# GpSimd's first weight splits move behind VectorE's first modulation

### What is the reference?

```python
def _ada_ln(x, t, W, b):
    emb = t @ W + b
    scale, shift = jnp.split(emb, 2, axis=-1)
    mu = x.mean(-1, keepdims=True)
    var = ((x - mu) ** 2).mean(-1, keepdims=True)
    xn = (x - mu) * jax.lax.rsqrt(var + EPS)
    return xn * (1.0 + scale) + shift
...
h = _ada_ln(x, t, n1_w, n1_b)
x = _attn(h, h, q1, k1, v1, o1_w, o1_b, H) + x
h = _ada_ln(x, t, n2_w, n2_b)
x = _attn(h, context, q2, k2, v2, o2_w, o2_b, H) + x
h = _ada_ln(x, t, n3_w, n3_b)
x = _ff(h, ff_w1, ff_b1, ff_w2, ff_b2) + x
```

### What does the change do?

GpSimd waits, before its first split, until VectorE has finished both modulated halves. The low part of `qk0_0a` goes to VectorE, between its two modulated halves, and the rounding of `v0_0` to ScalarE, between its two. The eight tables are issued after two further chunks (`v0_1` and `qk0_1`).

```diff
@@ chunks
         add_chunk(f"qk0_0{'ab'[part]}", a["w_qk0"][0, :, at], [t[:, at] for t in qk_or_ff],
-                  rounds="act")
-    add_v(0, 0)
+                  rounds="act", rests=("dve", "pool")[part])
+    add_v(0, 0, rounds="act")
     add_v(0, 1)
@@ sync
-            if c.index == SLOTS:
+            if c.index == SLOTS + 2:
 
                 for dst, name in TABLES:
@@ gpsimd
         norm_std(1)
-        do_split("qk0_0a", "qk0_0b", "v0_0", "v0_1")
+        pool.wait_ge(h_dve, 8)
+        do_split("qk0_0b", "v0_0", "v0_1")
         do_split("qk0_1")
@@ scalar
         do_round("qk0_0a", "qk0_0b")
         h_out(0)
+        do_round("v0_0")
         h_out(1)
@@ vector
         ada_out(0)
         h_out(0)
+        rest("qk0_0a")
         h_out(1)
```

### Where does the old version spend its time?

One profiled execution on the slowest core, in us unless ns is written; L12 is line 12 of the kernel. 1 busy time (PEld: TensorE's weight loads), 2 busy tenths in 40 slices (PEclk: granted clock), 3 DMA queues, 4 the chain that ended last, 5 costly groups with the idle time before them and its releaser, 6 DMA issues.

```text
span 387.7 us, 7243 instructions; the slowest of 8 cores (383.0 to 387.7 us)
## 1 busy us (share of the span) xinstructions
PE 360.8 (93%) x2624; PEld 295.2 (76%) x2624; DVE 290.7 (75%) x625; ACT 234.4 (60%) x518; POOL 227.1 (59%) x330
## 2 busy tenths in 40 slices
PE   4498999999999999999999999979999989989987
PEld 3386777777776778999999999757676656888977
DVE  2976489899998982587756988788888975479472
ACT  1257587686787872288455426328888899333372
POOL 4986840032379992379632759777678862263660
PEclk9889999999999999999999999999999999999999
DMA  6952002104034131004200235110101221030000
GB/s 196 257 193 73 1 3 81 41 17 135 14 151 164 58 106 56 2 17 150 83 0 2 58 133 161 58 56 0 54 3 56 67 96 56 2 109 2 2 0 27
DMA packets 8834, 26.53 MB, mean 68 GB/s; under 512 B 1216, under 2 KB 2528, under 8 KB 8800
## 3 DMA queue, kind: packets, MB, share of 16 engines
q1 hardware_dynamic: 8512, 25.87, 20.7%
q10 hardware_dynamic: 288, 0.21, 0.3%
HBM read 25.82 MB, written 0.26 MB: 67 GB/s over the span
## 4 chain that ended last, share of the span: by engine, by line
PE 72%; DVE 14%; ACT 7%; issue 3%; DMA 2%; POOL 1%; SPq 0%; DVEq 0%; ACTq 0%
PE bank L588 34%; PE bank L707 11%; PE bank L694 10%; PE bank L674 8%; PE bank L960 2%; ACT probs L1231 2%; PE bank L889 2%; DMA x<-x_dram 2%; ACT probs L1245 2%; PE bank L931 1%; DVE h_low L1492 1%; DVE h_low L1495 1%; DVE stage L1503 1%; PE bank L947 1%; DVE neg_max L1790 1%
## 5 line engine op out<-in xcount | busy, mean ns | idle before, releaser
L1231 ACT ACTIVATE probs<-bank,neg_max 128x512 f32<-128x512 f32 x96 | 65.8, 699 | 11.8 <-DVE neg_max L1694 11.8
L1694 DVE TENSOR_REDUCE neg_max<-bank 128x1 f32<-128x512 f32 x96 | 61.3, 680 | 8.1 <-PE bank L674 8.0
L1238 ACT ACTIVATE probs_t_or_rot<-bank 128x512 f32<-128x512 f32 x72 | 41.9, 606 | 27.0 <-PE bank L694 27.0
L694 PEld LDWEIGHTS bank<-ident,probs 128*128 128x128 f32 x384 | 42.0, 140 | 16.2 <-issue 7.1
L694 PE MATMUL bank<-ident,probs 128*128 128x128 f32 x384 | 52.6, 278 | 1.5 <-ACT probs_t_or_rot L1238 0.7
L707 PE MATMUL bank<-probs_t_or_rot,v_or_q 128*64 128x256 f32 x384 | 46.7, 385 | 0.2
L588 PE MATMUL bank<-h_high,qk_or_ff_high 128*128 128x256 f32 (+1 forms) x150 | 38.7, 340 | 5.7 <-ACT h_high L1158 4.0
L437 POOL TENSOR_TENSOR qk_or_ff_low<-stage,qk_or_ff_high 128x256 fp32r<-128x256 f32 x56 | 43.0, 798 | 0.5
L1714 DVE TENSOR_SCALAR probs<-probs,recips 128x512 f32<-128x512 f32 x64 | 38.4, 605 | 1.1
L588 PE MATMUL bank<-h_low,qk_or_ff_high 128*128 128x256 f32 (+1 forms) x150 | 36.0, 322 | 2.6 <-DVE h_low L1495 2.6
L707 PEld LDWEIGHTS bank<-probs_t_or_rot,v_or_q 128*64 128x64 f32 x384 | 25.8, 136 | 15.3 <-issue 4.8
(11 more groups left out here) (154 smaller groups left out, 889.4 us busy)
## 6 DMA issues: line engine op xcount, KB each, us to landing
stage<-w_out_dram SPq DMA_DIRECT2D x12, 512.0 KB, 3.4
stage<-w_qk_dram SPq DMA_DIRECT2D x7, 512.0 KB, 5.8
stage<-w_ff_dram SPq DMA_DIRECT2D x6, 512.0 KB, 3.4
stage<-ada_w_dram SPq DMA_DIRECT2D x5, 512.0 KB, 3.2
stage<-w_v_dram SPq DMA_DIRECT2D x4, 512.0 KB, 6.4
stage<-w_xq_dram SPq DMA_DIRECT2D x4, 512.0 KB, 4.0
stage<-ctx_k_dram SPq DMA_DIRECT2D x4, 384.0 KB, 3.5
stage<-ctx_v_dram SPq DMA_DIRECT2D x4, 384.0 KB, 4.4
```

The lines of the kernel that those rows point to most:

```text
L694: ins = pe.transpose(bank[TURN_BANKS[i % 2]][:, jt * P:jt * P + P], probs[:, i, jt * P:jt * P + P], ident[:, :])
L1231: act.activation(probs[:, i, :], bank[SCORE_BANKS[i]][:, :], ACT.Exp, bias=neg_max[:, n % 8:n % 8 + 1], scale=1.0, accum_out=sums[:, n % 8 ...
L1238: act.activation(probs_t(nq)[:, i % 2, :, it * P:it * P + P], bank[TURN_BANKS[i % 2]][:, :].rearrange("p (j i) -> p j i", j=JT), ACT.Copy) ...
L1694: dve.tensor_reduce(neg_max[:, n % 8:n % 8 + 1], bank[SCORE_BANKS[i]][:, :], AX.X, ALU.max, negate=True).then_inc(z.neg_max, 1)
```

### How long did it take before?

| what | value |
|---|---|
| time, median of the runs | 389.89 us |
| time of the profiled execution | 389.87 us |
| its span on the slowest core (core 0) | 387.7 us |
| spans of all eight cores | 383.0 to 387.7 us |
| mean granted TensorE clock, core 0 / core 1 | 0.991 / 1.000 |
| TensorE matmul busy | 360.8 us (93%) |
| VectorE busy | 290.7 us (75%) |
| ScalarE busy | 234.4 us (60%) |
| GpSimd busy | 227.1 us (59%) |

### Did it help?

Run time went down by 0.63%.

The kernel became slightly faster, by less than 1%: the ratio of the changed kernel to the kernel before is 0.9937, with a 95% interval of 0.9913 to 0.9960. On 390.24 us, the median of the kernel before in the same comparison, that is 2.5 us less, with 1.6 to 3.4 us inside the interval.

What follows compares the result with a forecast made beforehand. TensorE bounds the kernel, with VectorE on the chain in the first 23 us. About 3.2 us saved there, less VectorE's added split, ends the first matmuls 1.6 us earlier; 1.7 us taken off gives 388.2 us, range 386.4 to 389.8.

Steps and rivals of the forecast that it cites:

- VectorE's chain becomes shorter by 3.2 us: First modulation on VectorE: without GpSimd beside it, last normalisation, four sums and two low parts lose about 3.2 us.
- VectorE's split: Work put onto the chain before TensorE can begin: VectorE's split of 128x512, two pieces of 0.42 us.
- The first projections start near 16.2 us and end near 21.4, 1.6 us earlier than before: TensorE's 24 first matmuls start near 16.2 us, not the last 20 at 18.64, ending near 21.4 instead of 22.99.
- The gap before those matmuls, and so the clock, stays as it is: TensorE's idle gap before the first matmuls stays about as it is, so the granted clock stays at 0.56.
- GpSimd starts near 18.4 us and has the first value weights ready near 23.1, 1.1 us before TensorE wants them: GpSimd's splits: one and a half chunks at 3.16 us each; TensorE wants the value weights near 24.2 us.
- The tables' delay costs nothing: Issuing the tables later has no visible cost and lets the next weights land earlier.
- Nearly all of it reaches the end: Of the 1.7 us taken off at the start, nearly all reaches the kernel's end, since TensorE sets what follows.

### Why was the prediction right, and where it was off?

**The main cause of the measured outcome.** GpSimd's weight splits no longer run beside VectorE's first chain, the operations that make the first modulated half and on which TensorE waits. An operation of VectorE that reads two SBUF tensors takes about twice as long beside a GpSimd operation that reads SBUF: a sum 0.82 us instead of 0.42. With eight useless GpSimd additions put back beside the front of that chain, and all else as changed, the kernel took 390.1 us and the gain was gone (ratio 0.9998, against 0.9937 without them). The Trainium skill says the same on the page SBUF — State Buffer, section Who interferes with whom: a VectorE instruction with two SBUF inputs contends with a GpSimd instruction that reads SBUF, and one with at most one SBUF input, outside the 2-port modes, does not. The traces agree: VectorE's `h_t`, the modulation itself, whose tensor is in PSUM, took 0.54 us with and without GpSimd beside it. The same section of the Trainium skill names `cast` and `tensor_scalar` among those that can contend, and here the cast went from 0.29 us alone to 0.52 and 0.81 beside GpSimd, the last normalisation, a `tensor_scalar`, from 0.41 to 0.69 and 0.93.

**What the move does and what the wait does.** The wait alone gains nothing: with GpSimd's wait for the modulated halves and the late tables, but the first splits left to GpSimd, the kernel took 390.3 us (ratio 0.9994), since TensorE then waited for GpSimd's low part of `qk0_0a`. On VectorE that split cost 0.68 us. The move alone does gain: with the wait taken away the kernel took 388.8 us (ratio 0.9949), as GpSimd then began its first split near the end of the sums; the first scores began at 19.84 us as a mean, against 20.32 before and 18.27 with the wait. What the wait adds in the time, 0.5 us by the two ratios, is inside the intervals.

The prediction was 388.2 us in a range of 386.4 to 389.8; measured were 387.84 us. It took 1.7 us off 389.89; measured were 2.5 us off 390.24, so the times lie closer than the savings. Step by step:

- *VectorE's chain becomes shorter by 3.2 us.* Right in mechanism, a little small. On the profiled core the last normalisation went from 0.93 to 0.41 us (predicted 0.45), the sums' stretch from 3.45 to 1.5 us (1.65), the two low parts from 1.78 to 0.76 us (0.84). Not counted were the cast (0.52 to 0.29 us) and the first coefficient (0.45 to 0.16 us). From the coefficient to the first half's last low part it was 3.53 us before and 2.01 after. VectorE's split, priced at 0.84 us, took 0.68. But the sums were not slowed on every core: on three of the eight the way from x to the coefficient was 4.4 us already before, 6.9 us on the slowest. The slowest core sets the time, so its profile was the right one to price.
- *The first projections start near 16.2 us and end near 21.4, 1.6 us earlier than before.* This is the term that was mis-sized. They started at 14.53 and ended at 18.84 us on that core, 4.2 us earlier; over the eight cores the first scores came 2.05 us earlier (20.32 to 18.27). About 0.8 us of the profiled core's lead is x itself, which happened to land earlier there (8.18 to 7.39 us); over the cores it did not (7.0 us mean before, 7.2 after). The rest of the 1.7 us by which the start came ahead of the forecast is the cast and the coefficient (0.5), the split (0.2) and the sizes of the step above (0.3). Over the eight cores the first projections began no earlier at all: 14.38 us before, 14.37 after, as means. What the way from x to the coefficient lost, 0.87 us, was taken up by VectorE's split and by x. The gain lies behind that point: from the first projection to the first scores it was 5.94 us before and 3.90 after. Before, TensorE began without the low parts of the halves and then stood waiting for them, 0.4 to 1.7 us on each core (0.6 on the profiled core, where the prediction counts its last 20 matmuls from the end of that wait); after, it waited for nothing there. The waits of TensorE for low parts before, on core 3, whose clock was 1.00, from 12 to 23 us (us in total, times, longest):

```profile
PE bank L588 <- DVE h_low L1495: 1.7, 2, 0.9
```

- *The gap before those matmuls, and so the clock, stays as it is.* This step failed. On the profiled core TensorE stood idle for 3.8 us before (13.04 to 16.88) and 2.8 after (11.73 to 14.53), and the 24 matmuls ran partly at the upper level: 4.32 us instead of the predicted 5.2. Granted clock from 16 to 24 us, by core:

| core | 0 | 1 | 2 | 3 | 4 | 5 | 6 | 7 |
|---|---|---|---|---|---|---|---|---|
| before | 0.59 | 1.00 | 0.79 | 1.00 | 0.90 | 0.86 | 0.57 | 0.58 |
| after | 0.79 | 0.84 | 0.87 | 0.85 | 1.00 | 1.00 | 1.00 | 0.90 |

  The three cores that were lowest before, which were also the three slowest, are no longer near 0.58; cores 1 and 3 went the other way. Over the executions compared, the clock did rise: the mean granted clock of a core over its whole span was 0.9915 in 27 executions of the kernel before (those beside the experiments), 0.9951 in 9 of the changed one and 0.9887 in 9 with the useless additions. The share below 1.00 is 3.3 us of a span before and 1.9 after; so, as an estimate from these shares, the clock carries about 1.4 of the 2.6 us by which the mean span of these executions fell (385.9 to 383.3 us).
- *GpSimd starts near 18.4 us and has the first value weights ready near 23.1, 1.1 us before TensorE wants them.* Right in kind: it started at 16.04 us, was done at 20.24, and TensorE took them at 21.87, with 1.6 us to spare.
- *The tables' delay costs nothing.* With the tables early again the kernel took 386.7 us, ratio 0.9894 (0.9854 to 0.9933) against 0.9937 (0.9913 to 0.9960): the delay shows no gain, and a cost of one or two microseconds is not ruled out.
- *Nearly all of it reaches the end.* Right over the cores: 2.05 us earlier at the first scores, 2.4 us less in the mean span. One core became slower: core 3, whose x came 1.5 us later, from 383.0 to 383.9 us. On the profiled core the lead shrank from 4.2 us to 3.7 by 34 us (0.3 in the first scores, which took 1.84 us instead of 1.58, and 0.2 in the wait for ScalarE and VectorE behind the first softmax) and to 3.0 at the end; from 256 to 262 us its clock was 0.81, where it was 1.00 before.

Windows after, core 0 (us, busy of PE PEld DVE ACT POOL, granted clock, DMA share, GB/s), the stretch in which that last part was lost:

```profile
256.00:262.00 6.00, 6.00 (x25) 4.34 (x24) 3.23 (x8) 4.01 (x11) 3.83 (x5) 0.81 0.00 0
```

The prediction came out close partly because two errors stood against each other: it priced the start of the projections too late on the profiled core, and it took that one core's gain for the kernel's without asking what the other seven would gain. That the two nearly met is luck.

### What carries over to other kernels?

Where VectorE is on the chain and GpSimd has slack, look for VectorE operations with two SBUF inputs that take twice their duration elsewhere in the trace; holding GpSimd back for that stretch can be worth more than what GpSimd gets done in it. Move the one result that the next engine needs first off GpSimd at the same time, or the wait only changes places. Price such a change on the core that sets the time, and then look at the other cores, since one of them may set the time afterwards. When an experiment puts a disturbance back, compare where it falls, and not only whether the time returns.

### What did the runs show of the hardware?

VectorE bore most of the overlap, GpSimd little. In the kernel with the useless additions GpSimd did one in 0.68 us beside the sums (four in 2.73 us), against 0.58 us for an addition of zero of the same size beside a VectorE reduction from PSUM (four in 2.33 us, at 20.19 us after the change), while VectorE's sums came 0.76 us apart instead of 0.35. The section Who interferes with whom of the Trainium skill's page SBUF — State Buffer calls this contention an exclusive lock, and of VectorE's 2-port modes it says that whoever issues first has the shared ports for the whole instruction while the other is fully blocked. Were that so for the sums too, a sum and an addition in turn would take 0.35 + 0.58 = 0.93 us at least; the rows show 0.76 for a sum and 0.68 for an addition, so the measurement does not bear out a block for the whole instruction here, as far as GpSimd's spans in the profile can be trusted.

The clock's dip is not the same on every core at equal gaps. On cores 1 and 4 after the change TensorE stood idle for 2.8 us before the first projection alike (11.51 to 14.31 and 10.92 to 13.72 us); core 4 was granted 1.00 from 16 to 24 us, core 1 0.84.
